# Building the stacked q and k of a Taylor-attention block by DMA through DRAM instead of by TensorE transposes

## The chip, the cores and the metric

The kernel runs on 8 cores of one Trainium2 chip. Each core does the whole block for 4 of the 32 sequences and shares nothing with the others. The metric is the device time in microseconds of the slowest core, the median over runs. All times below are in us unless marked ns.

## What is computed

A macaron block: half a feed-forward step, an attention step, half a feed-forward step, each behind its own layer norm and added to `x` (32 sequences of 256 tokens, 128 features, fp32). The feed-forward layer is a ReLU MLP of width 512 whose two linear maps each have three rank-8 adapters that a softmax gate mixes per token. The attention has 16 heads, with 16 features for q and k and 8 for v. Its exponential is replaced by a second-order Taylor feature map:

```python
qf = taylor_exp(q); kf = taylor_exp(k)     # [1, x/rrd, (x (x) x)/(rd*sqrt(2))]
A = jnp.tril(jnp.einsum('bhnd,bhmd->bhnm', qf, kf))
y = jnp.einsum('bhnm,bhme->bhne', A, v)
z = 1.0 / (jnp.einsum('bhld,bhld->bhl', qf, jnp.cumsum(kf, axis=2)) + EPS)
return (y * z[..., None]).transpose(0, 2, 1, 3).reshape(b, l, NH * HD) @ Wo
```

The product of two feature vectors is a square in q.k plus a constant, up to a factor, so the kernel takes the score q.k of a head and squares it with a bias of 1.

## The kernel before

All matmul inputs are split into a high and a low fp16 part (the low part is the fp32 value less the high part), and each product is made of three matmuls: high by high, high by low and low by high.

**Stages.** For the core's four sequences b = 0 to 3 the kernel runs the first feed-forward (object `f1`), attention (`a`) and the second feed-forward (`f2`). They overlap at the seams. Every engine has one hand-written list of operations, and an engine works through its list in order: the lists are the schedule. Semaphores between them are counted. PE is TensorE, DVE VectorE, ACT ScalarE, POOL GpSimd, SP the engine that issues the DMAs.

**q and k.** `project(b, which)` (L617; which = 0 for q, 1 for k) makes 256 tokens x 256 columns (16 heads x 16 features), tokens on partitions, into the PSUM tile `psH[0]`. ACT copies the high part out as fp16 (`qk_hi`, L544), DVE subtracts for the low part (`qk_lo`, L465). `hi_again` (L471, L555) writes the high part a second time beside the low one. Every head then has rows of four blocks of 16: high, high, low and a zero block (in the other order for k), so that one product over 64 rows is the sum of all three partial products. `stack` (L631) turns these rows over with 32 TensorE transposes per sequence (16 for q, 16 for k) into PSUM, and four copies of 128 x 1024 bring them into `q_stack` and `k_stack` (L476 on DVE; of sequence 0 one is on ACT, L549).

**The scores and what follows.** Sequence b has 16 heads, eight pairs. `scores(b, k)` (L645) makes four matmuls into one of two PSUM places (`psH[1]` and `psY`, by turns); ACT squares 128 x 768 of it into `G` (`square`, L518); POOL puts zero over the part above the diagonal (`mask`, L578); `head_sums(b, j)` (L659) multiplies two pairs by v, 16 matmuls. A score waits for the square two places before it. ACT takes each half of the head sums out (`sums`, L526), `ytok` (L677) turns them over and adds the prefix sums of v, `normalise` (L487) divides, `yT` (L695) and `output` (L707) project.

**The loop.** In PE's list the loop over b = 0 to 2 runs from L1257 to L1292, and sequence 3 is written out behind it. Iteration b makes `project(b + 1)` first, then `scores(b, .)` with `v(b + 1)`, `xT(b + 2)` and the transposes of b + 1 put between them. Ahead of the loop, L1240 to L1254, are the projections and transposes of sequence 0, between the last pieces of `f1`. On POOL, `f1.residual(3)` and `a.rstd(2)` stand ahead of the first mask (L909 to L914).

Of the kernel before, what the change touches and what calls it, by code (L numbers as in the profile page):

```python
# [6 lines left out]
F16 = mybir.dt.float16  # L7
# [4 lines left out]
P = 128  # L12
# [16 lines left out]
SP = 4  # L29
AW = 2 * NH * FD + 2 * D  # L30
# [9 lines left out]
class FeedForward:  # L40
# [7 lines left out]
    def __init__(self, nc, ctx, name, mem, x_ready, groups, rounds, xT_banks, hidden_banks, y_banks, places, zsT0,  # L48
# [41 lines left out]
        self.hh, self.hl = sb("hh", [P, BATCH, HC, LEN], F16), sb("hl", [P, BATCH, HC, LEN], F16)  # L90
# [297 lines left out]
class Attention:  # L388
# [8 lines left out]
    def __init__(self, nc, ctx, name, mem):  # L397
# [13 lines left out]
        self.hi_again = sem("hi_again")  # L411
        self.stack_ps = sem("stack_ps")
        self.stacks = [sem(f"stacks{half}") for half in range(2)]
# [17 lines left out]
    def vector(self, e):  # L431
# [33 lines left out]
        def qk_lo(b, which):  # L465

            e.wait_ge(self.qk_hi, 2 * b + which + 1)
            e.tensor_tensor(m.qk[:, :, which, :, 1 + which, :], m.psQK[:, which, :, :, :],  # L468
                            m.qk[:, :, which, :, 0, :], ALU.subtract).then_inc(self.qk_lo, 1)

        def hi_again(b, which):  # L471

            e.wait_ge(self.qk_hi, 2 * b + which + 1)
            e.tensor_copy(m.qk[:, :, which, :, 2 - which, :], m.qk[:, :, which, :, 0, :]).then_inc(self.hi_again, 1)

        def stack(b, p, which, half):  # L476
# [34 lines left out]
        ops.stats, ops.mean_var, ops.norm, ops.xT_lo, ops.qk_lo, ops.hi_again = stats, mean_var, norm, xT_lo, qk_lo, hi_again  # L511
        ops.stack, ops.v_lo, ops.normalise, ops.yT_lo, ops.residual = stack, v_lo, normalise, yT_lo, residual
        return ops

    def scalar(self, e):
# [10 lines left out]
        def sums(b, half):  # L526

            e.wait_ge(self.sums_ps, 4 * b + 2 * half + 2)
            e.activation(m.YT[:, half, :], m.psU[:, half, :], ACT.Copy).then_inc(self.sums, 1)

# [5 lines left out]
        def v_hi(b, p):  # L536

            e.wait_ge(self.v_ps, b + 1)
            for t in range(ST):
                e.activation(m.vf[:, p, t, :, :, 0:HD], m.psV[:, t, :, :].rearrange("p (u r) c -> p u r c", r=2),  # L540
                             ACT.Copy)
            e.activation(m.vh[:, p, :, :, 0:HD], m.psV, ACT.Copy).then_inc(self.v_hi, 1)

        def qk_hi(b, which):  # L544

            e.wait_ge(self.qk_ps, 2 * b + which + 1)
            e.activation(m.qk[:, :, which, :, 0, :], m.psQK[:, which, :, :, :], ACT.Copy).then_inc(self.qk_hi, 1)  # L547

        def stack(b, p, which, half):  # L549

            e.wait_ge(self.stack_ps, 4 * b + 2 * which + half + 1)
            us = slice(4 * half, 4 * half + 4)
            e.activation(m.stack[which][:, p, us, :], m.psSt[:, us, :], ACT.Copy).then_inc(self.stacks[half], 1)

        def hi_again(b, which):  # L555

            e.wait_ge(self.qk_hi, 2 * b + which + 1)
            e.activation(m.qk[:, :, which, :, 2 - which, :], m.qk[:, :, which, :, 0, :], ACT.Copy).then_inc(self.hi_again, 1)
# [7 lines left out]
        ops.square, ops.sums, ops.xT_hi, ops.v_hi, ops.qk_hi, ops.yT_hi = square, sums, xT_hi, v_hi, qk_hi, yT_hi  # L566
        ops.stack, ops.hi_again = stack, hi_again
# [20 lines left out]

    def tensor(self, e):
# [27 lines left out]
        def project(b, p, which, stacks):  # L617

            if stacks:
                e.wait_ge(self.stacks[which], 2 * b)  # L620
            cols = slice(which * NH * FD, (which + 1) * NH * FD)
            for t in range(ST):
                out, tok = m.psH[0][:, which, t * NH * FD:(t + 1) * NH * FD], slice(t * P, (t + 1) * P)
                e.wait_ge(self.xT_hi, b + 1)
                mm(out, m.axh[:, p, tok], m.wqkh[:, cols], t == 0, False)
                mm(out, m.axh[:, p, tok], m.wqkl[:, cols], False, False)
                e.wait_ge(self.xT_lo, b + 1)
                last = mm(out, m.axl[:, p, tok], m.wqkh[:, cols], False, True)
            last.then_inc(self.qk_ps, 1)

        def stack(b, which, half):  # L631

            e.wait_ge(self.hi_again, 2 * b + which + 1)
            if which == 0:
                e.wait_ge(self.qk_lo, 2 * b + half + 1)
            else:
# [772 lines left out]
```

## Time and profile before

| | us |
|---|---|
| median of 3 runs | 104.36 (104.04 to 111.71) |
| profiled execution, slowest core: first to last instruction | 102.5 |
| the other seven cores of that execution | 100.5 to 101.7 |
| median of the runs less that span | 1.86 |

Of the profiled execution its span is given, and no separate time. The 1.86 us are taken as what lies around a span (the run at 104.04 leaves 1.54). The profile shows the slowest core, core 0. TensorE's clock was granted in full at 0.97 to 0.99 of the time, on all cores alike. The page gives each engine's busy time as a share of the span; matmuls overlap in the pipeline, so their busy time says little of the rate, and the distance from one matmul's start to the next one's says more. The chain of work that ended last is followed back from the end; "issue" in it is time in which nothing that the profile shows was waited for.

### The profile page before, as it was taken

The numbers are of one execution on the slowest core, as the hardware profiler recorded it, in microseconds if no ns is written. First come the engines' busy times: TensorE is split into PE (matmuls) and PEld (weight loads), VectorE is DVE, ScalarE is ACT, GpSimd is POOL, SyncE is SP. The second block draws the span as 40 slices with busy tenths as digits, with TensorE's granted clock in tenths as the row PEclk, the third lists the DMA queues.
The fourth block names the chain that finished last, engine by engine and source line by source line (L and its number), as shares of the span: only waits on it lengthen the run. The fifth ranks groups of instructions, "written<-read, shape, count | busy, mean of one in ns | idle before, by whom it ended". The sixth has DMA issues, their size and how long they took to land.

```text
span 102.5 us, 2820 instructions; the slowest of 8 cores (100.5 to 102.5 us)
## 1 busy us (share of the span) xinstructions
PE 88.8 (87%) x1107; PEld 64.6 (63%) x1107; DVE 76.6 (75%) x254; ACT 60.7 (59%) x124; POOL 45.2 (44%) x75
## 2 busy tenths in 40 slices
PE   5949936999997857999999998998999999999850
PEld 1316725997985744567467775774656789799720
DVE  4766989678898998986655648589466599987861
ACT  6025425705816949786978688669994355276040
POOL 5524589996022137383472338447954110102000
PEclk9999999599999999999999999999999999999985
DMA  2996000000000000000000000000000000001004
GB/s 57 140 252 235 2 0 0 6 3 3 0 0 6 0 3 0 0 6 0 0 6 0 0 6 0 0 10 0 0 6 0 0 0 6 0 0 51 6 7 147
DMA packets 1821, 2.46 MB, mean 24 GB/s; under 512 B 208, under 2 KB 1328, under 8 KB 1808
## 3 DMA queue, kind: packets, MB, share of 16 engines
q1 hardware_dynamic: 1808, 2.28, 8.7%
q8 instruction: 9, 0.15, 0.6%
q14 instruction: 4, 0.03, 0.1%
HBM read 1.76 MB, written 0.52 MB: 22 GB/s over the span
## 4 chain that ended last, share of the span: by engine, by line
PE 41%; DVE 31%; ACT 8%; issue 6%; DMA 6%; POOL 3%; SPq 2%; DVEq 0%; ACTq 0%
PE psH L593 10%; PE psB L593 8%; DMA x_sb<-x 6%; PE psH L642 6%; DVE ff_hl L213 5%; PE psY L291 4%; PE psH L291 4%; ACT G L523 4%; DVE att_xn L456 3%; PE psT L593 3%; DVE ff_xn_sb L161 2%; PE psY L593 2%; DVE ff_zg L203 2%; POOL ff_rs L275 2%; DVE ff_zs_sb L204 2%
## 5 line engine op out<-in xcount | busy, mean ns | idle before, releaser
L582 POOL TENSOR_SCALAR_AFFINE_SELECT G<-G 128x512 f32<-128x512 f32 x32 | 20.4, 641 | 16.3 <-ACT G L523 15.6
L523 ACT ACTIVATE G<-psH 128x768 f32<-128x768 f32 x16 | 13.1, 818 | 3.2 <-PE psH L593 3.1
L593 PE MATMUL psB<-G,vf 128*32 128x256 f32 (+1 forms) x256 | 13.7, 332 | 0.4 <-POOL G L582 0.4
L523 ACT ACTIVATE G<-psY 128x768 f32<-128x768 f32 x16 | 13.2, 825 | 0.2 <-PE psY L593 0.2
L213 DVE SCALAR_TENSOR_TENSOR ff_hl<-psH,ff_hh 128x512 f16<-128x512 f32 x15 | 10.0, 682 | 1.1 <-ACT ff_hh L255 1.0
L593 PEld LDWEIGHTS psB<-G,vf 128*32 128x32 f32 x256 | 6.7, 109 | 5.7 <-issue 2.1
L275 POOL TENSOR_TENSOR ff_rs<-ff_ve,neg_half 128x2 f32<-128x2 f32 x8 | 6.1, 769 | 9.3 <-DVE ff_ve L155 9.3
L291 PE MATMUL psY<-w2l,ff_hh 128*128 128x155 f16 x56 | 10.0, 247 | 0.0
L291 PE MATMUL psY<-w2h,ff_hh 128*128 128x155 f16 x56 | 10.0, 247 | 0.0
L255 ACT ACTIVATE ff_hh<-psH 128x512 f16<-128x512 f32 x15 | 8.2, 598 | 2.9 <-PE psH L291 2.9
L642 PE MATMUL psH<-ident,qk 128*128 128x128 f16 x128 | 8.9, 219 | 0.3 <-DVE qk L468 0.3
L241 ACT ACTIVATE ff_ex<-ff_lg 128x12 f32<-128x12 f32 (+1 forms) x9 | 1.9, 213 | 11.0 <-DVE ff_lg L190 10.9
L642 PEld LDWEIGHTS psH<-ident,qk 128*128 128x128 f16 x128 | 7.6, 98 | 1.0 <-issue 0.4
L291 PE MATMUL psH<-ff_xh,w1h 128*128 128x256 f16 x30 | 7.8, 284 | 0.0
L291 PE MATMUL psH<-ff_xh,w1l 128*128 128x256 f16 x30 | 7.7, 282 | 0.0
L161 DVE TENSOR_SCALAR ff_xn_sb<-x_sb,ff_mv,ff_rs 128x128 f32<-128x128 f32 x16 | 6.1, 477 | 1.8 <-POOL ff_rs L275 1.7
L250 ACT ACTIVATE ff_zsT<-psB 96x256 f16<-96x256 f16 (+1 forms) x11 | 4.5, 434 | 4.3 <-PE psB L323 4.3
L291 PE MATMUL psY<-w2h,ff_hl 128*128 128x155 f16 x56 | 6.7, 247 | 0.0
L468 DVE TENSOR_TENSOR qk<-psH,qk 128x512 f16<-128x512 f32 x8 | 5.4, 682 | 1.4 <-ACT qk L547 1.4
L576 POOL TENSOR_TENSOR att_rs<-att_ve,neg_half 128x2 f32<-128x2 f32 x4 | 2.8, 701 | 8.0 <-DVE att_ve L450 7.9
L1193 PE MATMUL psH<-warm 128*128 128x512 f16 x11 | 5.1, 632 | 1.2 <-DVE warm L929 1.2
L291 PEld LDWEIGHTS psY<-w2h,ff_hh 128*128 128x128 f16 x56 | 5.9, 105 | 0.2 <-DVE ff_hl L213 0.2
(175 smaller groups left out, 238.1 us busy)
## 6 DMA issues: line engine op xcount, KB each, us to landing
x_sb<-x SPq DMA_DIRECT2D x4, 128.0 KB, 4.6
out_x<-x_sb SPq DMA_DIRECT2D x4, 128.0 KB, 1.7
aw_in<-attention SPq DMA_DIRECT2D x1, 384.0 KB, 6.3
second_in<-second SPq DMA_DIRECT2D x1, 310.0 KB, 6.4
first_in<-first SPq DMA_DIRECT2D x1, 269.5 KB, 4.5
stack_in<-stack SPq DMA_DIRECT2D x1, 192.0 KB, 5.5
stack_in<-stack SPq DMA_DIRECT2D x1, 48.0 KB, 5.9
```

The lines of the kernel that those rows point to most:

```text
L161: last = e.tensor_scalar(self.xn_sb[:, s, t, :], self.x_tile(s, t), self.mv[:, s, t, 0:1], self.rs[:, s, t:t + 1], ALU.subtract, ALU.mult)
L213: e.scalar_tensor_tensor(out=self.hl[:, s, cs, :], in0=self.hidden_banks[s][k].rearrange("p (c n) -> p c n", n=LEN), scalar=0.0, in1=self. ...
L250: e.activation(place[:, seqs[0]:seqs[-1] + 1, :], ps, ACT.Copy).then_inc(self.zsT_sb, 1)
L255: e.activation(self.hh[:, s, 2 * k:2 * k + 2, :], self.hidden_banks[s][k].rearrange("p (c n) -> p c n", n=LEN), ACT.Relu).then_inc(self.h_ ...
L275: e.tensor_tensor(rs, ve, m.neg_half[:, 0:s1 - s0, :], ALU.pow).then_inc(self.rstd, s1 - s0)
L291: return e.matmul(out, lhsT, rhs, start=start, stop=stop, skip_group_check=True)
L468: e.tensor_tensor(m.qk[:, :, which, :, 1 + which, :], m.psQK[:, which, :, :, :], m.qk[:, :, which, :, 0, :], ALU.subtract).then_inc(self.q ...
L523: e.activation(m.G[:, k, :, 0:SW], m.psS[k % 2][:, :, 0:SW], ACT.Square, bias=1.0, scale=0.25 / (WS * WS)).then_inc(self.squares, 1)
L582: e.affine_select(out=g, in_=g, compare_op=ALU.is_ge, fill=0.0, base=0, pattern=[[0, SP], [1, P]], channel_multiplier=-1).then_inc(self.ma ...
L593: return e.matmul(out, lhsT, rhs, start=start, stop=stop, skip_group_check=True, **kw)
L642: last = e.transpose(m.psSt[:, u, t * P:(t + 1) * P], rows, m.ident16[:, :])
L1193: pe.matmul(m.psH[bank][:, 0, :], warm[:, 0:P], warm[:, :], start=True, stop=True, skip_group_check=True)
```

## The change

q and k are projected with the weights as the stationary operand, so that they come out transposed: (head, feature) rows on partitions, tokens along the free axis. The rows of one head go to DRAM in three blocks (high, low, high for q; high, high, low for k), and come back as stacks of 48 rows for each half of the partitions. The zero block is gone. All of it is on SP's queue. The projection of b + 2 is made in iteration b. ACT's `sums` and the fp32 copy of v go to DVE. The normalisation of the first two sequences, their projections and the places of some waits ahead of the loop are moved.

The DMA side (new methods of SP, called for b = 0 to 3, `spread` of q and k and then `stack` of q and k, behind the loads of SP's list):

```diff
+        def spread(b, which):
+
+            rows = m.rows[b, which].rearrange("(k three) n -> three k n", three=3)
+            once, twice = (1, (0, 2)) if which == 0 else (2, (0, 1))
+            e.wait_ge(self.qk_hi, 2 * b + which + 1)
+            for block in twice:
+                e.dma_start(rows[block], m.qk[:, b % 2, which, 0, :]).then_inc(self.spread[b][which], 16)
+            e.wait_ge(self.qk_lo, 2 * b + which + 1)
+            e.dma_start(rows[once], m.qk[:, b % 2, which, 1, :]).then_inc(self.spread[b][which], 16)
+
+        def stack(b, which):
+
+            e.wait_ge(self.spread[b][which], 3 * 16)
+            for h in range(2):
+                e.dma_start(m.stack[which][64 * h:64 * h + SROWS, b, :], m.rows[b, which, h * SROWS:(h + 1) * SROWS, :]).then_inc(
+                    self.stacked[b][which], 16)
...
+        m.qk = sb("qk", [P, 2, 2, 2, 2 * LEN], F16)
+        m.stack = [sb(n, [P, BATCH, NH // 2 * LEN], F16) for n in ("q_stack", "k_stack")]
+        m.rows = nc.dram_tensor("qk_rows", (BATCH, 2, 2 * SROWS, NH // 2 * LEN), F16, kind="Internal").ap()
```

The methods that change on TensorE and DVE:

```diff
+        def project(b, p, which):
+
+            if b:
+                e.wait_ge(self.qk_lo, 2 * b + which - 1)
+            if b >= 3:
+                e.wait_ge(self.y, b - 2)
+            for g in range(2):
+                cols = slice(which * NH * FD + g * P, which * NH * FD + (g + 1) * P)
+                out = m.psQK[:, which, g * LEN:(g + 1) * LEN]
                 e.wait_ge(self.xT_hi, b + 1)
+                mm(out, m.wqkh[:, cols], m.axh[:, p, :], g == 0, False)
+                mm(out, m.wqkl[:, cols], m.axh[:, p, :], False, False)
                 e.wait_ge(self.xT_lo, b + 1)
+                last = mm(out, m.wqkh[:, cols], m.axl[:, p, :], False, True)
             last.then_inc(self.qk_ps, 1)
...
+            if k == 0:
+                for which in range(2):
+                    e.wait_ge(self.stacked[b][which], 2 * 16)
...
+        def sums(b, half):
+
+            e.wait_ge(self.sums_ps, 4 * b + 2 * half + 2)
+            e.tensor_copy(m.YT[:, half, :], m.psU[:, half, :]).then_inc(self.sums, 1)
```

TensorE's list, ahead of the loop and in it:

```diff
             f1.second(2)
+            a.xT(0)
             f1.second(3, (0,))
+            pe.wait_ge(att_prep, ATT_PREP)
+            a.project(0, 0, 0)
+            a.project(0, 0, 1)
             f1.second(3, (1,))
+            a.xT(1)
             f1.zsT(3)
+            a.v(0, 0)
             f1.adapters2(2)
             f1.adapters2(3)
+            a.project(1, 1, 0)
+            a.project(1, 1, 1)
...
+                a.scores(b, 0, first)
                 if first:
                     pe.wait_ge(ff1.y_read[3], 1)
+                a.scores(b, 1, first)
+                if b >= 1:
                     a.head_sums(b - 1, 1 - p, 3, True)
+                a.v(b + 1, 1 - p)
+                a.scores(b, 2, first)
+                a.scores(b, 3, first)
                 if b + 2 < BATCH:
+                    a.xT(b + 2)
                 if b >= 1:
+                    a.ytok(b - 1)
                 a.head_sums(b, p, 0, not first)
+                a.scores(b, 4, first)
+                a.scores(b, 5, first)
                 a.head_sums(b, p, 1, not first)
                 if b >= 1:
+                    a.yT(b - 1)
+                if b + 2 < BATCH:
+                    a.project(b + 2, p, 0)
+                a.scores(b, 6, first)
+                if b + 2 < BATCH:
+                    a.project(b + 2, p, 1)
+                a.scores(b, 7, first)
                 a.head_sums(b, p, 2, not first)
+                if b >= 1:
+                    a.output(b - 1)
```

ACT's and DVE's lists ahead of the loop:

```diff
             f1.h_hi(3, 0)
+            a.xT_hi(0, 0)
             f1.h_hi(3, 1)
             act.wait_ge(att_prep, ATT_PREP)
             a.qk_hi(0, 0)
             a.qk_hi(0, 1)
+            f1.exps(3)
+            a.xT_hi(1, 1)
             f1.zsT(3)
+            a.v_hi(0)
+            a.qk_hi(1, 0)
+            a.qk_hi(1, 1)
             f1.y_out(2)
             f1.y_out(3)
...
             a.qk_lo(0, 0)
             a.qk_lo(0, 1)
+            f1.gates(3, between=[(a.norm, 1)])
+            a.xT_lo(1, 1)
+            a.vf(0, 0)
+            a.v_lo(0)
+            a.qk_lo(1, 0)
+            a.qk_lo(1, 1)
```

In ACT's loop the list is `square` 0 and 1, `v_hi(b + 1)`, `square` 2 and 3, `xT_hi(b + 2)`, `square` 4 and 5, `yT_hi(b - 1)`, `qk_hi(b + 2, 0)`, `square` 6, `qk_hi(b + 2, 1)`, `square` 7. In DVE's loop the order is now: `sums(b - 1, 1)`, `vf(b + 1)`, `v_lo(b + 1)`, (for b = 0) `norm(2)` and the statistics of 3, `xT_lo(b + 2)`, `normalise(b - 1)`, `sums(b, 0)`, `qk_lo(b + 2, .)` around `yT_lo(b - 1)`, `residual(b - 1)`. In the part behind it `sums(2, 1)` stands ahead of `f2.stats(1)`, `sums(3, 0)` ahead of `f2.xT_lo(0)`, and `sums(3, 1)` behind `f2.gates(0)`.

## Rows read from the trace of the kernel before

**Rows 1.** The page: the span, and the chain's shares by engine.
```profile
span 102.5 us, 2820 instructions; the slowest of 8 cores (100.5 to 102.5 us)
...
PE 41%; DVE 31%; ACT 8%; issue 6%; DMA 6%; POOL 3%; SPq 2%; DVEq 0%; ACTq 0%
```

**Rows 2.** Stretches: length, busy us (instructions) of each engine, PE clock, DMA share, GB/s.
```profile
38.25:47.59 9.34, 8.61 (x128) 5.35 (x124) 8.58 (x24) 7.62 (x15) 5.13 (x8) 1.00 0.01 2
47.59:58.39 10.80, 10.63 (x164) 7.19 (x160) 6.39 (x15) 8.78 (x18) 5.18 (x8) 1.00 0.01 2
58.39:69.32 10.93, 10.57 (x169) 7.42 (x165) 7.05 (x22) 8.62 (x17) 5.76 (x9) 1.00 0.01 4
```

**Rows 3.** The chain from 45 to 62 us: start, length, engine, tile, line.
```profile
50.81 0.37 PE psT L601 x2
...
51.52 1.01 PE psH L593 x10
...
53.59 0.44 PE psT L593 x6
54.03 0.89 PE psH L642 x16
54.92 0.27 PE psY L593 x4
55.19 0.79 PE psB L593 x16
...
58.47 1.42 PE psH L593 x12
59.88 0.33 PE psT L593 x6
```

**Rows 4.** Groups by form, 37.86 to 69.76 us: busy, mean ns, idle before.
```profile
L523 ACT ACTIVATE G<-psY 128x768 f32<-128x768 f32 x12 | 9.9, 826 | 0.0
...
L480 DVE COPY k_stack<-psH 128x1024 f16<-128x1024 f16 x7 | 4.7, 685 | 0.2 <-PE psH L642 0.2
...
L547 ACT ACTIVATE qk<-psH 128x512 f16<-128x512 f32 x6 | 3.6, 598 | 0.5 <-PE psH L593 0.4
...
L529 ACT ACTIVATE YT<-psB 128x256 f32<-128x256 f32 x5 | 2.1, 413 | 0.0
```

**Rows 5.** The timeline from 29 to 45 us: start, length, instructions, idle before.
```profile
31.30 0.16 DVE L188 TENSOR_REDUCE ff_mx<-psY 128x4 f32<-128x12 f32 x1
...
33.13 1.28 DVE L468 TENSOR_TENSOR qk<-psH,qk 128x512 f16<-128x512 f32 x2
...
34.98 0.66 ACT L261 ACTIVATE ff_y_sb<-psY 128x256 f32<-128x256 f32 x2
...
38.25 0.81 ACT L523 ACTIVATE G<-psH 128x768 f32<-128x768 f32 x1 [0.34 <-PE psH L593]
...
38.80 0.70 POOL L576 TENSOR_TENSOR att_rs<-att_ve,neg_half 128x2 f32<-128x2 f32 x1 [1.95 <-DVE att_ve L450]
...
39.54 1.24 DVE L456 TENSOR_SCALAR att_xn<-x_sb,att_mv,att_rs 128x128 f32<-128x128 f32 x2 [0.22 <-POOL att_rs L576]
```

**Rows 6.** The stores in the page's DMA issues: count, KB each, median us to landing.
```profile
out_x<-x_sb SPq DMA_DIRECT2D x4, 128.0 KB, 1.7
```

**Rows 7.** The line of the x loads, L837: issue time, and time to landing.
```profile
L837 SPq DMA_DIRECT2D x_sb<-x x4: 383/427/432, 0.8 to 3.6; - x4
DMA to landing us min/median/max: 2.5/4.6/6.3
```

**Rows 8.** The stretch with the fastest loads, columns as in rows 2.
```profile
7.00:9.00 2.00, 1.98 (x8) 1.24 (x9) 1.51 (x4) 1.12 (x3) 0.00 (x0) 1.00 0.96 277
```

**Rows 9.** A fall of the PE clock, and the seam; columns as in rows 2.
```profile
12.40:17.10 4.70, 1.90 (x18) 1.20 (x15) 4.24 (x9) 1.68 (x3) 4.35 (x7) 1.00 0.00 0
...
17.50:20.60 3.10, 3.10 (x31) 3.10 (x28) 1.99 (x4) 2.30 (x4) 3.04 (x5) 0.50 0.02 5
...
32.00:36.00 4.00, 3.11 (x42) 2.36 (x39) 3.74 (x11) 4.00 (x11) 0.72 (x2) 1.00 0.00 0
```

More of the change, by code:

```diff
@@ L29 @@
 SP = 4
+SROWS = 3 * FD
 AW = 2 * NH * FD + 2 * D
@@ L410, in __init__ @@
         self.qk_lo = sem("qk_lo")
[L411 to L413 removed]
+        self.spread = [[sem(f"spread{b}{w}") for w in ("q", "k")] for b in range(BATCH)]
+        self.stacked = [[sem(f"stacked{b}{w}") for w in ("q", "k")] for b in range(BATCH)]
         self.v_ps = sem("v_ps")
         self.v_hi = sem("v_hi")
+        self.vf = sem("vf")
         self.v_lo = sem("v_lo")
@@ L534, in xT_hi, with v_hi @@
             e.activation(m.axh[:, p, :], m.psT[:, 0:LEN], ACT.Copy).then_inc(self.xT_hi, 1)
-        def v_hi(b, p):
+        def v_hi(b):
             e.wait_ge(self.v_ps, b + 1)
[L539 to L542, printed above, removed]
+            e.activation(m.vh[:, b, :, :, 0:HD], m.psV, ACT.Copy).then_inc(self.v_hi, 1)
         def qk_hi(b, which):
             e.wait_ge(self.qk_ps, 2 * b + which + 1)
[L547 to L558, printed above, removed]
+            if b >= 2:
+                e.wait_ge(self.spread[b - 2][which], 3 * 16)
+            e.activation(m.qk[:, b % 2, which, 0, :], m.psQK[:, which, :], ACT.Copy).then_inc(self.qk_hi, 1)
         def yT_hi(b):
@@ L629, in project @@
             last.then_inc(self.qk_ps, 1)
[L631 to L636, printed above, removed]
-                e.wait_ge(self.qk_lo, 2 * b + 2)
-                e.wait_ge(self.stacks[half], 2 * b + 1)
-            for u in range(4 * half, 4 * half + 4):
-                for t in range(ST):
-                    rows = m.qk[:, t, which, 2 * u:2 * u + 2, :, :].rearrange("p h k c -> p (h k c)")
-                    last = e.transpose(m.psSt[:, u, t * P:(t + 1) * P], rows, m.ident16[:, :])
-            last.then_inc(self.stack_ps, 1)
@@ L675, in head_sums, with ytok @@
             last.then_inc(self.sums_ps, 1)
-        def ytok(b, p, projected, stacked):
+        def ytok(b):
             e.wait_ge(self.sums, 2 * b + 2)
-            if projected:
-                e.wait_ge(self.qk_lo, 2 * b + 6)
-            elif stacked:
-                for half in range(2):
-                    e.wait_ge(self.stacks[half], 2 * b + 4)
+            e.wait_ge(self.v_lo, b + 1)
+            e.wait_ge(self.qk_lo, min(2 * (b + 3), 2 * BATCH))
+            if b:
+                e.wait_ge(self.y, b)
             for t in range(ST):
@@ L847, in _ @@
             sp.dma_start(aw_in[:, :], attention).then_inc(att_there, 16)
+            a = att.sync(sp)
+            for b in range(BATCH):
+                for which in two:
+                    a.spread(b, which)
+                for which in two:
+                    a.stack(b, which)
             for s in range(BATCH):
```

266 lines of the change are left out of this document (100 added, 166 removed).

## The prediction

> **What bounds the kernel now.** I read the page first, for the span and for which engines carry the chain that ended last. The span is 102.5 us and TensorE has the largest share of the chain, 41%, DVE 31% [rows 1]. The stretches come next, because an average over three stages hides the limit of each. From the first square of sequence 0 (38.25) to the last matmul of iteration b = 2 before `output(1)` (69.32), TensorE is busy for 8.61 of 9.34, 10.63 of 10.80 and 10.57 of 10.93 us, at full clock, while ACT has 7.6 to 8.8, DVE 5.4 to 8.6 and POOL 5.1 to 5.8 us of work in each [rows 2]. So the loop waits for TensorE's list. The chain confirms it: between 50.8 and 59.9 it never leaves TensorE, and it names the pieces: the two groups of 16 transposes take 0.89 us each, a `head_sums` 0.79, a score 0.17 to 0.27, `ytok` 1.01, `project` of q and k 1.42, `v` 0.44, `xT` or `yT` 0.37, `output` 0.33 [rows 3]. DMA does nothing in the loop (share 0.01) [rows 2].
>
> **What it removes.** Each of the three iterations loses 32 transposes, 2 x 0.89 = 1.78 us of TensorE [rows 3], 5.3 us in all. DVE loses four copies of 0.685 us and ACT a `sums` of 0.41 us twice per sequence [rows 4]; DVE takes these on, and the copy of v, at about the same 0.41 each. Neither engine sets the pace in the loop, so this is worth nothing there except that ACT's work per iteration falls to about 7.5 us. Sequence 0 also loses its transposes, but ahead of the loop, where other things set the time (next). The matmuls of `project` stay the same in number and columns: 12 of 256.
>
> **The seam, sequence 0.** Before, the low parts of q and k are written from 33.13 to 34.41, and ahead of them in DVE's list stands the gate chain of `f1`'s last sequences, from 31.30 on [rows 5]. It moves behind them, so they end some 1.7 us sooner: 32.7. SP issues a DMA in 0.43 us [rows 7]. It sends q high twice, q low, k high twice, k low, in that order; as q's low part is there at about 32.0 and holds k's back, the last issue starts at 33.4. A store of 128 KB landed 1.7 us after issue [rows 6]: 35.1. The reads of q are issued from 33.8, those of k at 35.1 and 35.5. A load of 128 KB landed in 2.5 us at best, 4.6 in the middle and 6.3 at most with others in flight [rows 7]; four reads of 192 KB are 0.79 MB, 2.8 us at the 277 GB/s of the fastest stretch [rows 8]. I take 2.5 us and 0.7 for the larger size: the stacks of sequence 0 are there at 38.7. The bounds are 38.1 and, with 6.3, 41.9. I stay near the low end because nothing else is on the queues then, as for the first load.
>
> The Trainium skill, "SBUF — State Buffer", section "Door 1: The DMA port swizzle", says that partitions 0 to 63 reach only 8 of the 16 DMA ports, some 218 GB/s, and each read here fills 48 partitions of one half. By that, an estimate from the page, the four reads would need 3.6 us and not 2.8, and the stacks come at 39.5; no row before shows such a load.
>
> But ACT is later than the DMAs. Its list now has the projections of both sequences 0 and 1 ahead of the first square. The gate chain, about 1.9 us with 0.6 for `norm(1)` put inside, ends at 32.7 + 2.5 = 35.2. Then follow `zsT` on TensorE and on ACT, `v(0)`, `adapters2`: `project(1)` starts near 36.8. At full clock it takes 1.42 us, the last `qk_hi` 0.6 [rows 4] and the two `y_out` 0.66 [rows 5], so that the first square is at 39.5. At half clock `project(1)` takes 2.8, and the square comes at 40.9. It was at 38.25 [rows 5].
>
> **Which clock.** TensorE has little to do between 32.0 (end of `second(3)`) and 36.8: `xT(1)`, `zsT`, `v`, `adapters2`, some 1.4 us of 4.8. Before, it was busy for 3.11 of 4.00 us there and the clock stayed at 1.00; in the one stretch that resembles the new one, 1.90 busy of 4.70, the clock fell to 0.50 (1.2 GHz) right behind it, for 3.1 us of dense work [rows 9]. I take the fall. First square at 40.9: **2.65 us lost**.
>
> The Trainium skill has this pattern too ("TensorE: Matmul & The Clock Gate", section "Loop structure matters more than you think"): a wait for a DMA between bursts of matmuls makes the next burst run at half rate. It is the reason to look for such a wait, and its price here is the difference of the two first squares, 1.4 us.
>
> **The loop.** *Iteration 0.* `y_out` of `f1` now comes right ahead of the squares and not 3 us before them, and on POOL the two residuals that wait for it (about 0.7 each) and then `rstd(2)` (0.70) [rows 5] stand ahead of all masks. DVE needs 0.9 for the statistics in between, and `norm(2)` comes behind `v_lo(1)` and takes 1.24 us [rows 5] beside POOL. It ends at 44.4, and TensorE, in order, holds `xT(2)` until then. Behind that stand three `head_sums`, four scores and `project(2)`: 2.4 + 0.9 + 1.4 + 0.1 and `xT`'s own 0.4 = 5.2. The iteration ends at 49.6. *Iteration 1*: eight scores 1.8, four `head_sums` 3.2, `v` 0.4, `xT` and `yT` 0.7, `ytok` 1.0, `project` 1.4, `output` 0.3 = 8.9 [rows 3]. `scores(b, 1)` waits for the last square of the iteration before, the third item for its mask, and later `scores` 6 and 7 share ACT with `qk_hi`; I give these waits 1.2: 10.1. *Iteration 2* has neither `xT` nor `project`: 7.1 + 1.0 = 8.1. The first score of sequence 3 is at 49.6 + 10.1 + 8.1 = 67.8. Before it was at 69.32 + 0.44 = 69.76 [rows 2]. So from first square to there it is 26.9 us and not 31.5: **4.6 us gained**.
>
> The later stacks stay hidden: the low part of k of sequence 3 is ready about when iteration 2 begins, the round trip (0.9 issue, 1.7, 0.9, 3.2) is 6.7 us, and the cover is the 8.1 us of that iteration; each microsecond beyond is lost in full. The waits on SP hold only later stacks, as the stores of the output come 30 us afterwards.
>
> **The tail.** On DVE `sums(3, 0)` stands ahead of `f2.xT_lo(0)` and waits for `head_sums(3, 1)`. `z1` and all behind it move by that copy: **0.45 us lost**. DVE carries the chain in the second feed-forward [rows 1], so nothing absorbs it.
>
> **Sum.** -4.6 + 2.65 + 0.45 = -1.5. The profiled span of 102.5 becomes 101.0; with the 1.86 between span and median, 104.36 becomes 102.9 us.
>
> **The rivals.**
> 1. *The clock doesn't fall at the seam.* For: the work is spread over four small pieces, with no long hole. Against: rows 9. Iteration 0 begins 1.4 us sooner and ends at 48.6; the sum is -2.5: 101.9.
> 2. *The in-order waits in the loop vanish too.* Iterations at the engines' sums: ACT's 8.1 in the first, TensorE's 8.9 and 7.1 with a little, 24.7 in place of 26.9, from a first square at 39.5 to 40: 99.3 to 99.9. Against: the waits for squares and masks are there in any order.
> 3. *The DMA round trip is long: the kernel gets slower.* If each leg takes the 4.6 us that is the middle of the loads [rows 7] (eight cores do this at once), sequence 0's last store lands at 38.0, its stacks at 43.5, and the first square is 3 us later than above; sequence 3's round trip becomes 10.5 us under a cover of 8.1, 2.3 more. 102.9 + 5.3 = 108.2. With only the first leg or only sequence 0 hit, 105.9. It costs nothing up to stacks at 40.5, and the result is worse than before from 42.0 on, slower by 2% from 44.1. Against: stores landed in 1.7.
> 4. *The transposes only filled holes.* Taken out, the list waits for the squares instead: iterations 1 and 2 gain half as much, 1.7 less in all: 104.6, no change. For: ACT has 8.8 us of work in a stretch of 10.8 [rows 2]. Against: TensorE is 98% busy, the transposes with full starts.
>
> **Numbers.** Chances: forecast 0.35, rival 1 0.20, rival 2 0.12, rival 3 0.20, rival 4 0.13. The predicted time is the forecast's, 102.9. Within it the stall terms are known to about 0.8, so its own range is 102.0 to 103.8. The range of 100.2 to 106.0 leaves out rival 2 and the worse half of rival 3. A measurement of this kernel can tell about 2% (2.1 us) from no change, that is below 102.3 or above 106.4. Faster: rival 1 nearly whole, rival 2, and the low edge of the forecast, 0.37. Slower: rival 3 but for its mild part, 0.18, with a little of 4, 0.20. The rest is 0.43.
>
> **What would show it.** In the profile after: the first square at 40.9 and the stacks' reads landed at about 38.7; a PE clock of 0.5 somewhere from 36 to 41; `norm(2)` ending near 44.4; first scores of sequences 1, 2 and 3 at 49.6, 59.7 and 67.8; no wait for a DMA ahead of the scores of sequences 1 to 3; `f2.xT_lo(0)` right behind a `sums`. The forecast is wrong if the scores wait for `stacked` (rival 3), if the clock stays at 1.00 through the seam (rival 1), or if ACT's squares follow each other without a gap in iterations 1 and 2 while TensorE waits for them (rival 4).

## The result and the profile after

| | before | after |
|---|---|---|
| median of the runs | 104.57 (104.04 to 111.71) | 108.65 (108.19 to 111.09) |
| ratio, 95% interval | | 1.037 (1.032 to 1.043) |
| profiled execution, slowest core | 102.5 | 107.0 |
| the eight cores of it | 100.5 to 102.5 | 104.7 to 107.0 |
| mean granted clock of a core | 0.97 to 0.99 | 0.89 to 0.94 |

The kernel became slower by 3.7%; the prediction had 102.9 and a range up to 106.0. The one slow run of each kernel (111.71 and 111.09) is left out of the ratio. The page of the changed kernel, for its slowest core, core 3 (the span and the chain answer to [rows 1], the DMA issues to [rows 6]):

```profile
span 107.0 us, 2566 instructions; the slowest of 8 cores (104.7 to 107.0 us)
...
PEclk9985999999999587555899999999999999999998
DMA  2895000000015898390056854880000000000104
...
PE 31%; DVE 29%; DMA 18%; ACT 8%; issue 6%; SPq 4%; POOL 1%; ACTq 0%
...
L600 PE MATMUL psH<-q_stack,k_stack 48*128 48x256 f16 (+1 forms) x64 | 5.9, 267 | 3.9 <-DMA k_stack<-qk_rows 3.9
...
qk_rows<-qk SPq DMA_DIRECT2D x24, 128.0 KB, 2.5
q_stack<-qk_rows SPq DMA_DIRECT2D x8, 192.0 KB, 4.2
k_stack<-qk_rows SPq DMA_DIRECT2D x8, 192.0 KB, 4.5
```

DMA had 6% of the chain and has 18%; TensorE fell from 41% to 31%. And the clock line has a dent in the middle that the kernel before did not have there.

**The seam.** The chain from 31 us on (start, length, what): it is SP's issues and two DMA legs. In [rows 5] the first square had waited for TensorE, for 0.34 us.

```profile
30.74 1.30 DVE qk L469 x2
...
34.05 2.43 DMA qk_rows<-qk
...
36.84 4.45 DMA k_stack<-qk_rows
41.28 0.14 issue
41.42 0.52 PE psH L600 x4
...
41.96 1.51 ACT G L524 x2
```

ScalarE's timeline at the same place shows that it was free and waiting for TensorE, which waited for k's stack:

```profile
38.78 0.66 ACT L262 ACTIVATE ff_y_sb<-psY 128x256 f32<-128x256 f32 x2
41.96 0.81 ACT L524 ACTIVATE G<-psH 128x768 f32<-128x768 f32 x1 [2.52 <-PE psH L600]
```

The stretches, columns as in [rows 2] (the last three are the iterations, first square to first square, on this core):

```profile
36.00:38.00 2.00, 2.00 (x11) 1.35 (x9) 0.54 (x2) 0.60 (x1) 0.00 (x0) 0.50 1.01 176
38.00:40.00 2.00, 0.25 (x2) 0.00 (x0) 1.11 (x3) 1.15 (x3) 0.76 (x2) 0.99 0.90 238
40.00:42.00 2.00, 0.58 (x8) 0.43 (x8) 0.90 (x5) 0.04 (x1) 1.34 (x2) 0.86 0.93 289
42.00:44.00 2.00, 1.90 (x18) 0.82 (x14) 0.22 (x1) 2.00 (x4) 1.11 (x2) 0.50 0.32 96
44.00:46.00 2.00, 0.04 (x3) 0.01 (x1) 2.00 (x5) 1.15 (x2) 1.44 (x3) 0.50 0.68 176
46.00:48.00 2.00, 2.00 (x18) 0.87 (x18) 1.55 (x8) 0.38 (x1) 0.69 (x1) 0.50 1.00 193
...
41.96:54.11 12.15, 10.05 (x100) 4.70 (x96) 5.66 (x15) 7.46 (x12) 5.14 (x8) 0.60 0.38 91
54.11:64.78 10.67, 9.22 (x138) 5.82 (x138) 5.12 (x13) 7.96 (x14) 5.32 (x9) 1.00 0.63 150
64.78:74.31 9.53, 7.54 (x124) 4.47 (x120) 5.61 (x17) 6.50 (x10) 5.97 (x10) 1.00 0.63 153
```

TensorE is busy for 0.83 of the 4.00 us from 38 to 42, and right behind that its clock stands at 0.50 (1.2 GHz), in the view's next rows too, until past 50. (On cores 6 and 7 the clock had not risen again in between: it is at 0.50 from 35 us on.) There is a second hole in it, from 44 to 46, where it waits for `norm(2)`.

**Where the time went.** From each core's timeline I took the start of the first square of each sequence and, for sequence 3, of its seventh. Means over the eight cores, of this kernel and of those of the experiments below (the span is from first to last instruction):

| | first square | iter. 0 | iter. 1 | iter. 2 | seq. 3, to 7th square | rest | mean span |
|---|---|---|---|---|---|---|---|
| before | 37.11 | 11.37 | 10.92 | 9.61 | 5.59 | 26.69 | 101.29 |
| after | 41.38 | 12.11 | 10.62 | 8.86 | 5.47 | 27.39 | 105.83 |
| e1_fill | 41.61 | 9.65 | 10.68 | 8.83 | 5.47 | 27.36 | 103.60 |
| e2_direct | 38.27 | 11.49 | 10.67 | 8.75 | 5.48 | 27.39 | 102.05 |
| e3_direct_fill | 37.85 | 9.26 | 10.69 | 8.75 | 5.47 | 27.37 | 99.39 |
| e4_before_no_transposes | 37.34 | 10.75 | 10.27 | 8.95 | 5.48 | 26.71 | 99.50 |
| e8_ytok_first | 37.87 | 9.26 | 9.83 | 8.75 | 5.47 | 27.36 | 98.54 |
| e7_tail_sums_act | 38.05 | 9.26 | 10.69 | 8.75 | 5.47 | 26.81 | 99.03 |
| e10_best | 37.93 | 9.25 | 9.83 | 8.76 | 5.47 | 26.85 | 98.09 |
| e11_rstd_later | 37.85 | 9.26 | 9.83 | 8.16 | 5.48 | 26.72 | 97.30 |

After less before: +4.27 at the seam, +0.74, -0.30 and -0.75 in the iterations, -0.12 and +0.70 behind them: +4.54. So the seam is nearly the whole loss, and the loop, whose 96 transposes are gone, gives back only 0.31. How far the columns can be trusted: five kernels with the same seam (e3, e7, e8, e10, e11) have their first squares at 37.85 to 38.05, while their iterations repeat to 0.01 where nothing was changed.

### The profile page after: what moved, and what is told of

Same layout as the page of the kernel before. It is cut to its first block, busy times and chain, and to the rows that moved or that the text cites. A ratio compares the mean times of both kernels' runs of the same rounds, so it can differ in the third digit from the quotient of the medians.

```text
span 107.0 us, 2566 instructions; the slowest of 8 cores (104.7 to 107.0 us)
## 1 busy us (share of the span) xinstructions
PE 83.2 (78%) x979; PEld 57.5 (54%) x979; DVE 71.9 (67%) x245; ACT 55.2 (52%) x105; POOL 44.5 (42%) x73
## 4 chain that ended last, share of the span: by engine, by line
PE 31%; DVE 29%; DMA 18%; ACT 8%; issue 6%; SPq 4%; POOL 1%; ACTq 0%
DMA k_stack<-qk_rows 9%; PE psB L600 8%; PE psH L600 7%; PE psH L292 6%; DVE hl L214 5%; DMA first_in<-first 5%; DMA qk_rows<-qk 5%; ACT G L524 4%; PE psY L292 3%; DVE ff_zg L204 3%; DVE ff_xn_sb L162 3%; SPq L581 2%; DVE ff_zs_sb L205 2%; DVE qk L469 2%; DVE ff_xl L170 1%
## 5 line engine op out<-in xcount | busy, mean ns | idle before, releaser
L214 DVE SCALAR_TENSOR_TENSOR hl<-psH,hh 128x512 f16<-128x512 f32 x15 | 9.9, 684 | 0.9 <-ACT hh L256 0.7
L256 ACT ACTIVATE hh<-psH 128x512 f16<-128x512 f32 x15 | 8.3, 596 | 2.8 <-PE psH L292 2.8
L481 DVE COPY YT<-psB 128x256 f32<-128x256 f32 x8 | 3.4, 424 | 8.6 <-PE psB L600 8.3
L292 PE MATMUL psY<-w2h,hh 128*128 128x155 f16 x56 | 9.0, 232 | 0.0
L292 PE MATMUL psY<-w2l,hh 128*128 128x155 f16 x56 | 9.0, 231 | 0.0
L600 PE MATMUL psH<-q_stack,k_stack 48*128 48x256 f16 (+1 forms) x64 | 5.9, 267 | 3.9 <-DMA k_stack<-qk_rows 3.9
L242 ACT ACTIVATE ff_ex<-ff_lg 128x12 f32<-128x12 f32 (+1 forms) x9 | 1.9, 213 | 10.7 <-DVE ff_lg L191 10.6
L282 POOL TENSOR_TENSOR x_sb<-x_sb,ff_y_sb 128x256 f32<-128x256 f32 x3 | 2.1, 722 | 12.6 <-ACT ff_y_sb L262 12.6
L542 ACT ACTIVATE qk<-psH 128x512 f16<-128x512 f32 x8 | 4.8, 598 | 4.8 <-PE psH L600 4.8
L600 PE MATMUL psY<-q_stack,k_stack 48*128 48x256 f16 (+1 forms) x64 | 5.9, 267 | 0.7 <-ACT G L524 0.6
L292 PE MATMUL psY<-w2h,hl 128*128 128x155 f16 x56 | 6.2, 232 | 0.0
```

Source lines behind the costliest of these rows:

```text
L214: e.scalar_tensor_tensor(out=self.hl[:, s, cs, :], in0=self.hidden_banks[s][k].rearrange("p (c n) -> p c n", n=LEN), scalar=0.0, in1=self. ...
L256: e.activation(self.hh[:, s, 2 * k:2 * k + 2, :], self.hidden_banks[s][k].rearrange("p (c n) -> p c n", n=LEN), ACT.Relu).then_inc(self.h_ ...
L292: return e.matmul(out, lhsT, rhs, start=start, stop=stop, skip_group_check=True)
L481: e.tensor_copy(m.YT[:, half, :], m.psU[:, half, :]).then_inc(self.sums, 1)
L542: e.activation(m.qk[:, b % 2, which, 0, :], m.psQK[:, which, :], ACT.Copy).then_inc(self.qk_hi, 1)
L600: return e.matmul(out, lhsT, rhs, start=start, stop=stop, skip_group_check=True, **kw)
```

## The experiments

The theory after the result: (a) the DMA round trip sets the first square; (b) the hole it leaves puts TensorE at half clock, and iteration 0 pays for that; (c) the transposes were worth much less than their 5.3 us, since the chain of squares and masks takes over. Rivals: the round trip only runs beside a late ScalarE list; the clock is no matter; the loop's gain is eaten by the new order. Unless said otherwise the edits stand on the changed kernel. The kernel before ran beside each set, at 104.74, 103.92 and 104.79; ratios are against it. e1 to e4 ran together, then e5 to e8, then e9 to e12.

**e1_fill: matmuls that nobody reads, put into the holes.** The operands are those of the warm-up at the kernel's start, the target a free PSUM bank.

```diff
+            pe.wait_ge(ff1.h_lo, 8)
+            fill(6)
             a.xT(1)
+            fill(3)
             f1.zsT(3)
...
             a.project(1, 1, 1)
+            fill(20)
...
+                if first:
+                    pe.wait_ge(att.qk_lo, 4)
+                    fill(6, 0)
                 if b + 2 < BATCH:
                     a.xT(b + 2)
```

> The changed kernel, with matmuls of zeros put into TensorE's holes at the seam: 6 before xT(1), 3 before zsT, 20 after project(1) while the stacks of sequence 0 are on their way, 6 before xT(2). Nothing else moves, the DMAs neither. Theory A (the loss is TensorE's half clock in iteration 0, from 35.5 to 51.5 us): the clock stays near 1.00 to 54 us, iteration 0 shortens from 11.8 to about 9 us, the kernel from 108.6 to about 106. Theory B (the loss is the late stacks alone: first square held to 41.96 and a wait of 3 us ahead of sequence 3): the late stacks are as late as before, the time stays within 0.5 us of 108.6.

106.35 us, ratio 1.014 (1.009 to 1.020). The first square stays where it was (41.61), iteration 0 falls from 12.11 to 9.65. Its stretches:

```profile
40.00:44.00 4.00, 3.08 (x27) 1.35 (x25) 0.17 (x1) 1.22 (x2) 1.04 (x2) 1.00 0.82 232
44.00:48.00 4.00, 2.93 (x30) 1.27 (x32) 3.26 (x10) 2.36 (x5) 2.49 (x5) 1.00 0.56 144
```

With TensorE kept busy the clock stays at 1.00. The half clock cost 2.5 us, all of it in iteration 0, none ahead of the first square. (All the holes are filled at once here; what each of them costs isn't told apart.)

**e2_direct: from SBUF to SBUF, without DRAM.** Every one of the 128 rows of q and k goes straight to its place among the 128 rows of the stack, as four blocks again: the three products and, in place of the zeros, low by low.

```diff
+            highs, lows = ((0, 2), (1, 3)) if which == 0 else ((0, 1), (2, 3))
+            for part, blocks, there in ((0, highs, self.qk_hi), (1, lows, self.qk_lo)):
+                e.wait_ge(there, 2 * b + which + 1)
+                for block in blocks:
+                    e.dma_start(m.stack[which][block:P:4, b, :], m.qk[:, b % 2, which, part, :]).then_inc(
+                        self.stacked[b][which], 16)
```

> The stacks are built by DMA straight from SBUF to SBUF, with no leg through DRAM: the row of a head's feature stands at partition 4k + block, with four blocks (high, low, high, low of q; high, high, low, low of k), so each block is one DMA of 128 partitions to 32, and the product also has low by low. 8 issues a sequence in place of 10, one landing in place of two. Theory B: the stacks of sequence 0 are there at about 37.5 instead of 41.3, the first square follows y_out at 39.5 (2.4 less), and the wait of 3 us ahead of sequence 3 is gone: 108.6 becomes about 103. Theory A: the clock falls at the seam all the same, iteration 0 stays at 11 to 12 us, and only what the waits cost is won: 105 or more.

105.35 us, ratio 1.009 (1.005 to 1.012). Its issue line, and one of its stretches:

```profile
L581 SPq DMA_DIRECT2D q_stack<-qk x16: 530/603/981, 30.2 to 61.5; - x16
L581 SPq DMA_DIRECT2D k_stack<-qk x16: 600/602/602, 33.0 to 64.0; - x16
...
DMA to landing us min/median/max: 2.0/2.1/2.6
```

```profile
44.00:46.00 2.00, 2.00 (x28) 0.96 (x24) 0.76 (x3) 0.80 (x2) 0.43 (x1) 0.50 0.00 0
```

One leg of 2.1 in place of 2.5 and 4.4, and the first square moves from 41.38 to 38.27: the round trip was what it waited for, and its price at the seam is 3.1 us. TensorE still runs at 0.50 in most of 42 to 48, so iteration 0 stays at 11.49.

**e3_direct_fill: both.** The edit of e2 with that of e1, where the third `fill` has 4 matmuls in place of 20.

> Both: stacks by DMA from SBUF to SBUF, and zero matmuls in the holes of the seam (6, 3, 4 and 6). If the two causes add up, the sum of both gains: about 101, below the kernel before (104.6). If one contains the other, the same time as the better one of the two alone.

101.94 us, ratio 0.972 (0.969 to 0.976). In mean span e1 takes 2.23 us off the changed kernel and e2 3.78, in sum 6.01; together they take 6.44. So they are two separate losses, nearly additive. With both gone the transposed projection is a gain of 2.8%.

**e4_before_no_transposes: the kernel before, without its transposes in the loop.** The scores of sequences 1 to 3 read sequence 0's stacks; the transposes and the stack copies of sequences 1 to 3 are left out.

```diff
-                a.stack(b + 1, 0, 0)
-                a.stack(b + 1, 0, 1)
...
-                a.stack(b + 1, 1, 0)
-                a.stack(b + 1, 1, 1)
```

> The kernel before without the transposes and stack copies of sequences 1 to 3; their scores read the stacks of sequence 0, so the output is not the reference's. Nothing takes their place. This is the gross worth of what the change removes in the loop. The prediction's premise (TensorE's list bounds the loop): 5.3 us less, 104.6 becomes 99.3 to 100. Rival 4 (the transposes filled holes between squares): about half, 102 or more.

102.76 us, ratio 0.978 (0.972 to 0.983). Each iteration loses 0.62 to 0.66 us (11.37, 10.92, 9.61 become 10.75, 10.27, 8.95), 1.93 in all of the 5.3 that the transposes occupy. TensorE's waits from 37 to 69 us in e4 (line waited for: us, times, longest):

```profile
PE psB L593 <- POOL G L582: 1.4, 4, 0.4
PE psT L601 <- DVE att_xn L456: 1.4, 2, 1.0
PE psY L593 <- ACT G L523: 1.1, 4, 0.4
PE psT L707 <- DVE vl L485: 0.6, 2, 0.3
```

In the kernel before, the view from 37 to 70 us has 1.4 for `att_xn` too, but 0.4 for squares by `psY` and none for masks or `vl`. So waits for masks (1.4), squares (0.7 more) and v's low part (0.6) take the place of 2.7 of the 3.4 us that the transposes occupied and that did not come back; the other 0.7 is in no wait of this view. These waits were covered by TensorE's own work and became visible when it went.

**e5_wide: fewer and wider reads.** Through DRAM, with stacks of four blocks, so that one read of 512 KB fills all 128 partitions.

```diff
-            for h in range(2):
-                e.dma_start(m.stack[which][64 * h:64 * h + SROWS, b, :], m.rows[b, which, h * SROWS:(h + 1) * SROWS, :]).then_inc(
+            e.dma_start(m.stack[which][:, b, :], m.rows[b, which]).then_inc(self.stacked[b][which], 16)
```

> The changed kernel, through DRAM as it is, but with rows at 4k + block and a fourth block (low by low), so that each stack comes back in one read of 512 KB over all 128 partitions instead of two of 192 KB over 48. A third more bytes, the same two legs. One look, for the landing time of the read. If the 4.4 us of the reads come from reaching only half of the ports at a time, the read lands in 4 us or less although it is larger. If they come from the bytes and the other cores' traffic, it takes 5 us or more, and the first square comes later than in the changed kernel.

One run, 114.29 us; first square at 44.27 in the mean. The page's DMA issues, and two stretches of core 3 in which sequence 0's reads had the engines to themselves:

```profile
qk_rows<-qk SPq DMA_DIRECT2D x32, 128.0 KB, 2.7
q_stack<-qk_rows SPq DMA_DIRECT2D x4, 512.0 KB, 5.7
k_stack<-qk_rows SPq DMA_DIRECT2D x4, 512.0 KB, 5.2
```

```profile
38.00:40.00 2.00, 0.00 (x0) 0.00 (x0) 1.22 (x4) 0.88 (x3) 1.32 (x2) 0.50 0.73 201
40.00:42.00 2.00, 0.00 (x0) 0.00 (x0) 0.37 (x3) 0.00 (x0) 0.78 (x2) 0.50 0.94 191
```

A sequence moves 1.05 MB of reads instead of 0.79 (1.33 times), and a read lands in 5.2 to 5.7 us instead of 4.2 to 4.5 (1.25 times). Reading to all partitions brought hardly any rate for sequence 0: 201 and 191 GB/s, where the changed kernel's reads moved 176 from 36 to 38 and 193 from 46 to 48. So the 48 partitions of one half are not shown as the cause of the long reads. They are not excluded as a smaller part of it either: in a later stretch of core 3, from 48 to 50, the wide reads moved 285.

**e6_yout, e7_tail_sums_act, e8_ytok_first: three details, each on top of e3.** e6 puts `y_out(2)` and `y_out(3)` of the first feed-forward ahead of `qk_hi(1, .)` on ScalarE. e7 takes `sums(2, 1)`, `sums(3, 0)` and `sums(3, 1)` back to ScalarE. e8 puts `ytok(b - 1)` ahead of `xT(b + 2)` on TensorE.

```diff
-            a.qk_hi(1, 0)
-            a.qk_hi(1, 1)
             f1.y_out(2)
             f1.y_out(3)
+            a.qk_hi(1, 0)
+            a.qk_hi(1, 1)
...
-                if b + 2 < BATCH:
-                    a.xT(b + 2)
                 if b >= 1:
                     a.ytok(b - 1)
+                if b + 2 < BATCH:
+                    a.xT(b + 2)
```

> Stacks from SBUF to SBUF with the filled seam (101.9 us), and on ACT the two y_out of the first feed-forward ahead of qk_hi(1, .) instead of behind them. The prediction put norm(2), late because of y_out, the residuals and rstd(2), on the path of iteration 0. If that is so, y_out 1.2 us sooner takes 0.5 to 1 us off; if iteration 0 is set by the order of squares and masks, the time stays within 0.3.

101.95 us, ratio 0.981 (0.974 to 0.988); iteration 0 is 9.37, not shorter than e3's 9.26. `norm(2)` starts 2.5 us behind the first square on every core of both kernels (on core 3 at 39.56 with `y_out` early and at 39.41 with it late), though `y_out` ends 1.9 us ahead of that square in the one and right at it in the other: it isn't `y_out` that it waits for.

> The same base (101.9), with the last three sums, sums(2, 1), sums(3, 0) and sums(3, 1), back on ACT at their old places; those of the loop stay on DVE. The prediction charged 0.45 us for sums(3, 0) ahead of f2.xT_lo(0): then 101.5. If ACT's list is as tight there, no change.

101.07 us, ratio 0.971 (0.965 to 0.978). The part behind sequence 3's seventh square falls from 27.37 to 26.81, by 0.56, and is then what it was before the change (26.69) within 0.12.

> The same base (101.9), with ytok(b - 1) ahead of xT(b + 2) in TensorE's list. In the base xT(3) holds the list for 0.92 us until v_lo(2) is written, a wait that the prediction had not counted. If it is a real stall, ytok fills it: 101.1 to 101.3. If the wait only moves to the next place that needs a mask, no change.

101.05 us, ratio 0.970 (0.962 to 0.978). Iteration 1 falls from 10.69 to 9.83, and nothing else moves. In e3 TensorE has this wait, and in e8 it doesn't:

```profile
PE psT L606 <- DVE vl L486: 0.9, 1, 0.9
```

`xT(3)` waited for `v_lo`, and `ytok`, which could have run, stood behind it.

**e9_loop_act: the loop's copies back on ScalarE.** The kernel of e7; `vf` and both `sums` of the loop are ScalarE's again, `sums(b - 1, 1)` behind `square(b, 3)`.

```diff
                 a.square(b, 2, b == 0)
                 a.square(b, 3, b == 0)
+                if b >= 1:
+                    a.sums(b - 1, 1)
...
                 a.square(b, 5, b == 0)
+                a.sums(b, 0)
```

> The direct copies with fillers and with the tail's sums on ScalarE (the kernel of e7), and in addition what the change moved inside the loop is moved back: vf and both sums of a sequence run on ScalarE again, not on VectorE. It is to be read beside e7 (101.07 us, first square of sequence 0 to that of sequence 3 27.7 us). ScalarE gets some 3 x 1.2 us of evictions back. Theory (ScalarE is the loop's second bound, its relief was worth something): the stretch from the first square of sequence 0 to that of sequence 3 grows by 0.8 to 2.5 us over e7's, time 101.9 to 103.5 us. Rival (TensorE and the chain of squares and masks set the pace, the relief only moved idle time): the stretch stays within 0.3 us of e7's, time 100.8 to 101.4 us. A small gain could also come (0 to 0.5 us), if VectorE's list (v_lo, ahead of xT of the next sequence) is shortened by it.

105.22 us, ratio 1.005 (1.002 to 1.009), where e7 had 0.971. From the first square of sequence 0 to that of sequence 3 it takes 32.3 us in the mean and e7 28.7 (not 27.7, as the expectation has it): 3.6 more, above the theory's upper end. TensorE's largest wait on core 5, and two stretches of that core:

```profile
PE psH L611 <- ACT YT L535: 2.8, 2, 2.1
```

```profile
60.20:62.20 2.00, 0.02 (x2) 0.00 (x0) 0.43 (x1) 2.00 (x5) 0.88 (x3) 1.00 0.56 194
62.30:66.50 4.20, 4.20 (x51) 2.28 (x51) 1.78 (x8) 1.51 (x2) 1.45 (x3) 0.68 0.01 4
```

`ytok` waits 2.1 us for `sums(b - 1, 1)`, which stands behind two squares, and behind that hole the clock falls again. Iteration 0, where ScalarE gets `vf(1)` and `sums(0, 0)` back but no `sums(b - 1, 1)`, has 9.26 us in both kernels; iterations 1 and 2 have 11.6 and 11.1 on this core instead of 10.7 and 8.75. So the place of `sums(b - 1, 1)` is what the longest wait shows, and ScalarE's busy time alone cost nothing in iteration 0; in iterations 1 and 2 the two weren't tried apart. In the kernel before, it stood one pair of squares sooner; that place wasn't tried here, and what the move is worth against it stays open.

**e12_one_at_a_time: one read under way at a time.** Through DRAM, and SP waits for each read's landing before it issues the next.

```diff
+                e.wait_ge(self.stacked[b][which], 16 * (h + 1))
```

> The changed kernel (through DRAM), but SyncE waits for each read of a stack's half before it issues the next, so that the core has one such read of 192 KB under way, not four. The reads took 4.2 to 4.5 us there (medians), where the nearest rows of before led me to 3.2. Theory (they share the engines with each other and with the next sequence's stores): one alone lands in 2.5 to 3.3 us. Rival (a read of this form, 96 rows on 48 partitions, costs this whatever is beside it): 3.9 to 4.5 us each. In both cases the stacks of sequence 0 are ready later than in the changed kernel, since four in line take 10 to 18 us, and the kernel as a whole is slower, 112 to 122 us; the time itself tells the two apart only roughly.

131.88 us, more than the 112 to 122 expected, since every sequence's stacks now come late. The landing times are what it was for:

```profile
q_stack<-qk_rows SPq DMA_DIRECT2D x8, 192.0 KB, 3.1
k_stack<-qk_rows SPq DMA_DIRECT2D x8, 192.0 KB, 2.7
```

A read alone lands in 2.7 to 3.1 us, one with others beside it in 4.2 to 4.5. So 1.1 to 1.8 us of the read are the core's own other DMAs. In the changed kernel these are the other reads of the sequence and, behind them, the stores of the next; e12 keeps both away, and doesn't tell them apart. SP's timeline of the changed kernel, core 3:

```profile
36.49 0.77 SPq L589 DMA_DIRECT2D k_stack<-qk_rows  x2
37.72 1.15 SPq L581 DMA_DIRECT2D qk_rows<-qk  x2
```

(The other seven cores do the same in both kernels; what they add isn't told apart.)

**e10_best and e11_rstd_later: the parts that helped, together.** e10 is e3 with the edits of e7 and e8. e11 moves one more operation, on GpSimd:

```diff
-                    if b == BATCH - 2 and k == 3:
+                    if b == BATCH - 2 and k == 5:
                         f2.rstd(0, 1)
```

> Three parts together: direct copies from SBUF to SBUF with fillers, the tail's sums of sequences 2 and 3 on ScalarE, and ytok of the sequence before ahead of xT of the one after next on TensorE. Alone, on top of the first, the second took 0.56 us from the tail and the third 0.86 us from iteration 1. They lie in different stretches, so theory: they add, mean span of the cores 98.0 us, time about 100.4 us where before is 104.4, ratio 0.961 to 0.966. Rival: ytok ahead of xT needs sums that come later than v_lo in some other place and takes the tail's gain back, ratio 0.970 as with one of them.

100.73 us, ratio 0.959 (0.952 to 0.966); mean span 98.09. They add.

> e10 with one more edit: on GpSimd the rstd of the last feed-forward's first sequence stands behind mask(2,5), not behind mask(2,3). In e8's profile it waits 0.95 us there for VectorE's variance, and four masks of sequence 2 then run one behind the other for 2.39 us, while TensorE waits 1.0 us for a mask. Theory (that wait is on the path): iteration 2, from the first square of sequence 2 to that of sequence 3, goes from 8.75 to 7.9-8.3 us, time 0.5 to 0.9 us under e10. Rival (TensorE only waits elsewhere, for squares): within 0.2 us of e10. Rival on the other side: norm of the last feed-forward comes later and its transposes are late by about 0.7 us, e10's time or up to 0.5 above.

99.63 us, ratio 0.949 (0.943 to 0.955): the fastest kernel of this study, 5.1% under the kernel before. Iteration 2 falls from 8.76 to 8.16; that 0.60 is what the edit is shown to be worth, of 0.8 by which the mean span falls. GpSimd's timeline in e10 and then in e11 (core 4 of each) shows the wait that went, and that the four masks in a row went with it:

```profile
61.52 0.69 POOL L276 TENSOR_TENSOR ff_rs<-ff_ve,neg_half 128x2 f32<-128x2 f32 x1 [0.95 <-DVE ff_ve L156]
62.17 2.40 POOL L571 TENSOR_SCALAR_AFFINE_SELECT G<-G 128x512 f32<-128x512 f32 x4
```

```profile
63.05 1.34 POOL L571 TENSOR_SCALAR_AFFINE_SELECT G<-G 128x512 f32<-128x512 f32 x2 [0.89 <-ACT G L524]
64.35 0.69 POOL L276 TENSOR_TENSOR ff_rs<-ff_ve,neg_half 128x2 f32<-128x2 f32 x1
65.00 1.22 POOL L571 TENSOR_SCALAR_AFFINE_SELECT G<-G 128x512 f32<-128x512 f32 x2
```

## Why the prediction was wrong

The forecast was -1.5 us; the medians show +4.1 and the profiled cores +4.54 in the mean. The forecast's absolute times are those of core 0, whose first square came 1.1 us behind the mean of the cores, so the steps are compared by differences, or on core 3 where a chain is read. Step by step:

- **The stacks' landing: too early by 2.6 us.** Forecast 38.7, upper bound 41.9; measured 41.3. The low parts were done at 32.04, sooner than the 32.7 of the forecast. But SP's issues took about 0.59 us, one of them 0.84, and not 0.43, so that the last store was issued at 34.05 (forecast 33.4: +0.65); it landed in 2.43 and not 1.7 (+0.7); and the read took 4.45 and not 3.2 (+1.25). Each price was taken from a DMA of another form in [rows 6, 7]. The reason given for staying low, "nothing else is on the queues then", was the error behind the largest: the core's own DMAs are that traffic, as e12 shows. The 277 GB/s of [rows 8] was no price for the reads either: from 36 to 38 and from 46 to 48, where the stacks' reads have the DMA engines to themselves and keep them fully busy, they moved 176 and 193. (The 289 from 40 to 42 are nearly all stores of sequence 1.)
- **"ACT is later than the DMAs": wrong.** ScalarE was through with `qk_hi` and `y_out` at 39.44 on core 3, and the first square was not there until 41.96. The forecast charged the seam 2.65 us, all to ScalarE's list. With the DMAs out of the way (e2) the list costs 38.27 - 37.11 = 1.16, half clock and all, so that estimate was 1.5 us too long; the DMAs, charged at nothing, cost the 3.1 us on top. The two misses have opposite signs, and the first square of this core (41.96, forecast 40.9) looks more nearly right than either step.
- **The clock falls: right; its price: too small and in the wrong place.** I charged 1.4 us, all ahead of the first square, from one `project`. The clock did read 0.50 from 36 to 38, but that lies under the DMA wait. With the DMAs out of the way it shows ahead of the first square, but with 0.4 us and not 1.4 (38.27 in e2, 37.85 in e3). What cost time was the half clock behind the hole of 38 to 42: iteration 0 ran at 0.60 in the mean (forecast: at full clock), and e1 prices it at 2.5 us, e3 against e2 at 2.2. The Trainium skill, "TensorE: Matmul & The Clock Gate", section "Loop structure matters more than you think", has a burst behind a DMA wait run at half rate; this trace agrees, and here the burst was almost a whole iteration.
- **Iteration 0, forecast 8.7, measured 12.11.** 2.5 of the 3.4 are the clock. That `norm(2)` would come late and hold `xT(2)` was right (its end forecast 3.5 us behind the first square, measured 45.93 - 41.96 = 4.0), but not because of `y_out` and the residuals: e6 moves `y_out` and nothing follows. It stands behind `v_lo(1)` in VectorE's list, which waits for ScalarE's `v_hi`, which waits for the squares.
- **Iterations 1 and 2, forecast 10.1 and 8.1, measured 10.62 and 8.86.** The allowance for waits was 0.5 and 0.8 too small. Two in-order stalls were missed, and each is shown by moving one operation: `ytok` behind an `xT` that waits for `v_lo` (0.86, e8), and `f2.rstd(0, 1)` in front of masks (0.60, e11).
- **"Loop gain 4.6": it was 0.3.** Besides the clock this is rival 4's mechanism, and stronger than it had it: the transposes were worth 1.93 of 5.3 (e4). TensorE being busy for 98% of a stretch [rows 2] was read as "the loop waits for TensorE's list"; it also meant that its work hid waits of about the same length for squares and masks.
- **Later stacks hidden: right, but for 0.8 us on one core.** The chain of core 3 has one more wait for a DMA ahead of the scores of sequence 3, a round trip of 66.14 to 73.80; iteration 2 is 9.53 there and about 8.75 on the other seven. From k's low part (64.50) to the landing it is 9.3 us there and 8.0 to 8.5 on the other seven, not the 6.7 of the forecast; an iteration of 8.75 covers the latter just so. Rival 3's price for sequence 3 (2.3) did not come.

```profile
66.14 2.50 DMA qk_rows<-qk
...
69.00 4.80 DMA k_stack<-qk_rows
73.80 0.14 issue
73.94 0.35 PE psH L600 x4
```

- **The tail: right.** Forecast 0.45, measured 0.56 (e7, both copies and `sums(2, 1)` together).
- **The port rule.** By the Trainium skill, "SBUF — State Buffer", section "Door 1: The DMA port swizzle", the estimate was stacks at 39.5. They came at 41.3, so that estimate was nearer than mine. But the wide reads of e5, which reach all partitions, moved only 201 and 191 GB/s at the same place, so its mechanism isn't shown as the cause here.

**The rivals.** Rival 1 (the clock stays) was wrong. Rival 3 (a long round trip) and rival 4 (the transposes filled holes) were both right in mechanism, and at once; I had given each its chance alone, and no case in which they come together. Rival 3 put "slower by 2%" at stacks from 44.1 on; it came with stacks at 41.3, since ScalarE's list ended 1.5 us sooner than I had it (the wait costs from stacks at about 39 on, not from 40.5), the wait brought the half clock with it, and the gain to be set against it was not there.

## What to carry to other kernels

A wait at a seam is charged twice if TensorE has nothing to do in it: 3.1 us for the DMA and 2.2 to 2.5 for the clock behind it; a shorter path takes back the first, matmuls without a reader in the hole the second, each for itself. Work taken off an engine that is 98% busy is worth what the next chain leaves, here 36% (1.93 of 5.3 us); take it out of the kernel before, with nothing put in its place, and measure, before building the replacement. And where a new schedule has in-order lists, look for one operation that stands waiting in front of others that could run: two such moves brought 1.5 us, where all the transposes were worth 1.9.

## What the runs showed of the hardware that was not expected

- A DMA from SBUF to SBUF of 128 KB, whose rows go to every fourth partition, landed in 2.1 us with a spread of 2.0 to 2.6 (e2), less than a store of the same size to DRAM in the changed kernel (2.5; 2.1 to 3.5).
- SP's issue of a DMA from 128 partitions took 586 to 603 ns in the median, that of a stack's read from DRAM 362 to 436, and the loads of x 427 [rows 7].
- With the DMA engines busy for all of a stretch, the stacks' reads moved 176 and 193 GB/s on a core (share 1.01 and 1.00); a stretch with nearly only stores (281 of its 289 GB/s are in their 1 KB packets, the reads' are of 4 KB) moved 289 at a share of 0.93.
- Matmuls nobody reads kept the clock at 1.00 through a wait of more than 3 us and delayed nothing that can be seen: the first square of e1 is 0.2 us behind that of the changed kernel.
